# Last stage of a four-stage transformer kernel: output weight split in an earlier stage, attention output in two kept buffers, block 0 transposed tile by tile

**Trace summary.** One profiled execution on the slowest core, in us unless ns is written; L12 is line 12 of the kernel. 1 busy time (PEld: TensorE's weight loads), 2 busy tenths in 40 slices (PEclk: granted clock), 3 DMA queues, 4 the chain that ended last, 5 costly groups with the idle time before them and its releaser, 6 DMA issues. The chain is left out here.

```text
span 2456.7 us, 45629 instructions
## 1 busy us (share of the span) xinstructions
PE 2304.2 (94%) x14725; PEld 1679.1 (68%) x14725; DVE 1610.5 (66%) x2869; ACT 1262.4 (51%) x2202; POOL 1170.4 (48%) x705
## 2 busy tenths in 40 slices
PE   6599989879999999999999999779999999999999
PEld 1367667656666666666666666457787787877887
DVE  6456556468889888898988889555444444444443
ACT  2134333368888888888888888532211212112121
POOL 4333332189998998899879988111000010000100
PEclk9699999989999999999999999889999999999999
DMA  6378888899999999999999999242201211011100
GB/s 231 107 263 304 285 286 285 304 405 356 329 331 372 331 331 330 371 328 332 340 344 351 336 340 328 68 132 74 78 26 64 67 40 56 30 64 61 46 34 18
DMA packets 242873, 539.06 MB, mean 219 GB/s; under 512 B 29805, under 2 KB 83053, under 8 KB 242810
## 3 DMA queue, kind: packets, MB, share of 16 engines
q1 hardware_dynamic: 232312, 525.35, 60.2%
q10 hardware_dynamic: 10498, 12.94, 1.6%
HBM read 420.73 MB, written 117.47 MB: 219 GB/s over the span
## 5 line engine op out<-in xcount | busy, mean ns | idle before, releaser
L987 POOL TENSOR_TENSOR b_bias<-b_bias,b_mask 128x1024 f32<-128x1024 f32 x448 | 946.1, 2151 | 149.3 <-DMA b_mask<-mask_scratch 76.3
L1084 ACT ACTIVATE b_prob<-b_bias,b_negmax 128x1024 f32<-128x1024 f32 x512 | 588.4, 1149 | 99.2 <-DVE b_negmax L1146 96.0
L1146 DVE CUSTOM_DVE_ANT_0 b_bias<-b_p_s,b_bias 128x1024 f32<-128x1024 f32 x512 | 619.9, 1211 | 28.3 <-POOL b_bias L987 16.8
L1155 DVE COPY b_probt<-b_p_tb 128x512 f32<-128x512 f32 x512 | 352.6, 689 | 100.6 <-PE b_p_tb L1023 100.6
L1494 ACT ACTIVATE f_act_f<-f_p_h,f_b 128x512 f32<-128x512 f32 x128 | 87.2, 686 | 579.9 <-PE f_p_h L1407 579.9
L1005 PE MATMUL b_p_s<-b_key,b_q 128*128 128x512 f32 x1024 | 366.4, 439 | 19.8 <-DMA b_q<-q_scratch 14.5
L1355 POOL TENSOR_TENSOR f_yb<-f_y,f_b 128x512 f32<-128x512 f32 x32 | 41.2, 1287 | 714.4 <-DVE f_y L1522 705.8
L1023 PEld LDWEIGHTS b_p_ta<-k_ident,b_prob 128*128 128x128 f32 x2048 | 235.8, 141 | 132.2 <-issue 81.1
L1023 PE MATMUL b_p_ta<-k_ident,b_prob 128*128 128x128 f32 x2048 | 315.4, 277 | 8.8 <-ACT b_probt L1093 3.6
L1023 PE MATMUL b_p_tb<-k_ident,b_prob 128*128 128x128 f32 x2048 | 322.4, 280 | 0.0
L1093 ACT ACTIVATE b_probt<-b_p_ta 128x512 f32<-128x512 f32 x512 | 298.9, 584 | 18.2 <-PE b_p_ta L1023 9.1
(11 more groups left out here) (199 smaller groups left out, 2830.0 us busy)
## 6 DMA issues: line engine op xcount, KB each, us to landing
b_bias<-in_fside_Bx16xSxS SPq DMA_DIRECT2D x512, 512.0 KB, 5.4
b_key<-k_scratch SPq DMA_DIRECT2D x64, 512.0 KB, 5.8
b_q<-q_scratch SPq DMA_DIRECT2D x64, 512.0 KB, 6.7
q_scratch<-a_out_hi SPq DMA_DIRECT2D x64, 256.0 KB, 2.4
q_scratch<-a_out_lo SPq DMA_DIRECT2D x64, 256.0 KB, 2.4
k_scratch<-a_out_hi SPq DMA_DIRECT2D x64, 256.0 KB, 3.9
k_scratch<-a_out_lo SPq DMA_DIRECT2D x64, 256.0 KB, 3.4
c_xin<-in_x SPq DMA_DIRECT2D x4, 2048.0 KB, 13.1
```

The lines of the kernel that those rows point to most:

```text
L987: pool.tensor_tensor(bias[:, buf, :], bias[:, buf, :], mask[:, r, :], ALU.add).then_inc(masked, 1)
L1084: act.activation(prob[:, j % NPROB, :], bias[:, j % NBIAS, :], ACT.Exp, bias=negmax[:, h % 2, col:col + 1], scale=-1.0, accum_out=total[:, ...
L1146: dve.tensor_tensor_reduce(bias[:, j % NBIAS, :], p_s[j % 2][:, :], bias[:, j % NBIAS, :], -1.0, NO_KEY, ALU.add, ALU.min, negmax[:, h % 2 ...
L1155: dve.tensor_copy(probt[:, h % 2, r // 2, NKC // 2:NKC, t * P:(t + 1) * P], p_tb[j % 2][:, :].rearrange("p (c n) -> p c n", n=P)).then_inc ...
```

**Old kernel.**

| what | value |
|---|---|
| median of 3 runs | 2461.97 us |
| profiled execution, its own time | 2458.5 us |
| span of its trace | 2456.7 us |
| PE busy | 2304.2 us (94%) |
| VectorE / ScalarE / GpSimd busy | 66% / 51% / 48% |
| mean granted TensorE clock | 0.974 of full speed |

**Computes.**

```python
x = _ln(src) * (1.0 + scale) + shift
q, k, v = heads(x @ Wq + bq), heads(x @ Wk + bk), heads(x @ Wv + bv)
scores = einsum('bhqd,bhkd->bhqk', q / sqrt(32), k) + attention_bias
probs = softmax(where(src_mask, -inf, scores))
ctx = merge(einsum('bhqk,bhkd->bhqd', probs, v))
x = x + (ctx @ Wo + bo)                # last stage begins here
h = _ln(x) * g2 + beta2
u = h @ W1 + b1                        # 512 -> 2048
return x + (u * sigmoid(1.702 * u)) @ W2 + b2
```

**Change tried.**

- `Wo` is loaded once during the projections (1 MB, on the sync queue), split there by GpSimd after its last block, and kept on chip until the last stage; its four pieces drop out of the stream of weights.
- The attention output has two buffers that live as long as the kernel. The first two tiles of block 0 are loaded at the end of the attention stage's sync queue, ahead of that stage's last four stores; in the later blocks tiles 0 and 1 are loaded one block ahead.
- In block 0 the loads are reordered, normalization follows each tile, and each tile is transposed as soon as it is normalized into four banks (the accumulators of the down product, free at that time). ScalarE reads those banks for the high part, VectorE makes its own copy and the low part, and the first two up products run piece by piece behind them.
- `yb` takes over half of `ht_f` instead of having its own buffer, with waits that keep the two uses apart.

The core of the diff:

```diff
@@ projections @@
+            sp.dma_start(wo_raw[:, :, :], io["L1_cond_Wo"].rearrange("(c p) n -> p c n", p=P)).then_inc(wo_in, 16)
...
+            pool.wait_ge(wo_in, 16)
+            pool.tensor_copy(keep["wo"][0][:, :, :], wo_raw[:, :, :]).then_inc(wo_hi, 1)
+            pool.wait_ge(wo_hi, 1)
+            pool.tensor_tensor(keep["wo"][1][:, :, :], wo_raw[:, :, :], keep["wo"][0][:, :, :].bitcast(F32), ALU.subtract).then_inc(wo_lo, 1)
...
@@ attention, end of the sync queue @@
+            for i in range(2):
+                sp.wait_ge(ctx_out[i], 16 * HG * HG // 2)
+            for t in range(2):
+                load_context(sp, scratch, keep, 0, t)
             for h in range(HG):
...
@@ before feed_forward @@
+def load_context(sp, scratch, keep, n, t):
+
+
+    ctx_blk = scratch["ctx"].rearrange("(b g h) (f w d) (t q) -> b f w t h d g q", g=KC, h=HG, f=2, w=2, t=2)
+    for h in range(HG):
+        sp.dma_start(keep["cx"][t % 2][h * HD:(h + 1) * HD, :, :],
+                     ctx_blk[n // 2, n % 2, t // 2, t % 2, h]).then_inc(keep["cx_in"][t % 2], 16)
...
@@ feed_forward @@
-        cx = k.sb("cx", [P, KC, P])
...
-        yb = k.sb("yb", [P, D])
...
+        yb = ht_f[:, 1, :]
...
-        pieces = [(wo_v[c], wo, (c, slice(0, D))) for c in range(KC)]
-        pieces += [(w1_v[0, c], w1, (c, slice(0, D))) for c in range(KC)]
+        pieces = [(w1_v[0, c], w1, (c, slice(0, D))) for c in range(KC)]
...
+                at_least(sp, cx_set, NT * n + t - 1)
+                load_context(sp, scratch, keep, n, t)
...
-            load_pieces(0, KC)
-            load_cx(0, 0)
             load_y(0)
-            sp.dma_start(b1[:, 0, :], io["L1_cond_b1"].rearrange("(f p) -> p f", p=P)).then_inc(small_in, 16)
+            load_pieces(0, FIRST)
             sp.dma_start(g2[:, :], io["L1_cond_g2"].rearrange("(c p) -> p c", p=P)).then_inc(small_in, 16)
             sp.dma_start(beta2[:, :], io["L1_cond_beta2"].rearrange("(c p) -> p c", p=P)).then_inc(small_in, 16)
-            sp.dma_start(b2[:, :], io["L1_cond_b2"].partition_broadcast(P)).then_inc(small_in, 16)
-            for t in range(1, NT):
+            sp.dma_start(b1[:, 0, :], io["L1_cond_b1"].rearrange("(f p) -> p f", p=P)).then_inc(small_in, 16)
+            sp.dma_start(b2[:, :], io["L1_cond_b2"].partition_broadcast(P)).then_inc(b2_in, 16)
+            for t in range(2, NT):
                 load_cx(0, t)
-                load_pieces(KC + t - 1, KC + t)
-                if t >= 2:
-                    store_yb(0, t - 2)
+                load_pieces(FIRST + t - 2, FIRST + t - 1)
+                store_yb(0, t - 2)
             for t in range(NT - 2, NT):
+                load_cx(1, t - 2)
                 store_yb(0, t)
-            load_pieces(FIRST - 1, FIRST)
...
+            pool.wait_ge(b2_in, 16)
...
+                    if t == 0:
+                        at_least(pool, lo_set, KC * n)
...
+            def transpose_first():
+
+                for t in range(NT):
+                    pe.wait_ge(ln_set, t + 1)
+                    for c in range(KC):
+                        last = pe.transpose(p_o[c][:, t * P:(t + 1) * P], y[:, t, c * P:(c + 1) * P], keep["ident"][:, :])
+                        if t == NT - 1:
+                            last.then_inc(t_ps, 1)
+
+            def up_first():
+
+                for part in (ht_hi, ht_lo):
+                    for f in range(2):
+                        cols = slice(f * P, (f + 1) * P)
+                        for c in range(KC):
+                            pe.wait_ge(hi_set if part is ht_hi else lo_set, c + 1)
+                            if part is ht_hi:
+                                pe.wait_ge(w_lo, c + 1)
+                                pe.matmul(p_h[f][:, :], w1[0][:, c, cols], ht_hi[:, c, :], start=c == 0, stop=False)
+                                pe.matmul(p_h[f][:, :], w1[1][:, c, cols], ht_hi[:, c, :], start=False, stop=False)
+                            else:
+                                last = pe.matmul(p_h[f][:, :], w1[0][:, c, cols], ht_lo[:, c, :], start=False, stop=c == KC - 1)
+                        if part is ht_lo:
+                            last.then_inc(up_ps, 1)
...
-                for c in range(KC):
-                    transpose(n, c)
+                transpose_first()
+                up_first()
 
             def slot(m, last):
-                up(m, 0)
-                up(m, 1)
+                if not (isinstance(m, int) and m == 0):
+                    up(m, 0)
+                    up(m, 1)
...
+                if c == 1:
+                    act.wait_ge(yb_out, 16 * NT * (n + 1))
...
-                cut(0, KC)
                 for t in range(NT):
                     high_cx(n, t)
-                cut(KC, FIRST)
-                act.wait_ge(small_in, 64)
+                    cut(t, t + 1)
+                act.wait_ge(small_in, 48)
                 act.activation(b1[:, 1, :], b1[:, 0, :], ACT.Copy, scale=1.702).then_inc(b1_set, 1)
                 act.wait_ge(b1_set, 1)
                 for c in range(KC):
-                    normed(n, c)
+                    act.wait_ge(t_ps, c + 1)
+                    act.activation(ht_hi[:, c, :], p_o[c][:, :], ACT.Identity, scale=g2[:, c:c + 1], bias=beta2[:, c:c + 1]).then_inc(hi_set, 1)
...
-                cut(0, KC)
                 for t in range(NT):
                     low_cx(n, t)
+                    cut(t, t + 1)
                     if t:
                         attended(n, t - 1)
+                    if t > 1:
+                        normalize(n, t - 2)
+                normalize(n, NT - 2)
                 attended(n, NT - 1)
-                for t in range(NT):
-                    normalize(n, t)
-                cut(KC, FIRST)
-                dve.wait_ge(small_in, 64)
+                normalize(n, NT - 1)
+                dve.wait_ge(small_in, 48)
                 for c in range(KC):
+                    dve.wait_ge(t_ps, c + 1)
+                    dve.wait_ge(hi_set, c + 1)
+                    at_least(dve, lo_set, c - 1)
+                    if c == 1:
+                        dve.wait_ge(yb_out, 16 * NT)
+                    dve.tensor_scalar(ht_f[:, c % 2, :], p_o[c][:, :], g2[:, c:c + 1], beta2[:, c:c + 1], ALU.mult, ALU.add).then_inc(htf_set, 1)
                     low(n, c)
```

More of the change, by code:

```diff
@@ L476, in projections @@
         x = k.sb("x", [P, NT, D])
+        wo_raw = k.sb("wo_raw", [P, KC, D])
         xt = k.sb("xt", [P, KC, TB])
@@ L510, in projections @@
         out_ps, qk_act, qk_lo, v_set, bq_set, mask_set = (k.sem(n) for n in ("out_ps", "qk_act", "qk_lo", "v_set", "bq_set", "mask_set"))
+        wo_in, wo_hi, wo_lo = k.sem("wo_in"), k.sem("wo_hi"), k.sem("wo_lo")
         ctx.callback(k.close)
@@ L1198, in feed_forward @@
         k = Scope(nc, ctx, "f_")
-        wo = [k.sb(f"wo{i}", [P, KC, D], F32R) for i in range(2)]
+        wo, cx, cx_in = keep["wo"], keep["cx"], keep["cx_in"]
         w1 = [k.sb(f"w1{i}", [P, KC, FF], F32R) for i in range(2)]
         w2 = [k.sb(f"w2{i}", [P, FC, D], F32R) for i in range(2)]
-        cx = k.sb("cx", [P, KC, P])
         cx_hi = k.sb("cx_hi", [P, 2, KC, P], F32R)
@@ L1225, in feed_forward @@
         t_bank = p_f + p_h
-        w_in, small_in, cx_in, y_in, yb_out, yb_in, o_out = (
-            k.sems("w_in", NT), k.sem("small_in"), k.sem("cx_in"), k.sem("y_in"), k.sem("yb_out"), k.sems("yb_in", NT), k.sems("o_out", NT))
+        w_in, small_in, b2_in, y_in, yb_out, yb_in, o_out = (
+            k.sems("w_in", NT), k.sem("small_in"), k.sem("b2_in"), k.sem("y_in"), k.sem("yb_out"), k.sems("yb_in", NT), k.sems("o_out", NT))
         w_hi, w_lo, b1_set, cx_hi_set, cx_set, proj_ps, y_set, bn_set, stats_set, eps_set, rstd_set = (
@@ L1233, in feed_forward @@
                                "act_lo_set", "down_ps", "out_ps", "o_set"))
+        k.taken.extend(cx_in)
         ctx.callback(k.close)
         block = ctx.enter_context(nc.Block())
-        wo_v = io["L1_cond_Wo"].rearrange("(c p) n -> c p n", p=P)
         w1_v = io["L1_cond_W1"].rearrange("(c p) (g n) -> g c p n", p=P, n=D)
         w2_v = io["L1_cond_W2"].rearrange("(f p) n -> f p n", p=P)
-        pieces = [(wo_v[c], wo, (c, slice(0, D))) for c in range(KC)]
-        pieces += [(w1_v[0, c], w1, (c, slice(0, D))) for c in range(KC)]
+        pieces = [(w1_v[0, c], w1, (c, slice(0, D))) for c in range(KC)]
         FIRST = len(pieces)
@@ L1258, in feed_forward @@
         out_blk = out.rearrange("b (n t p) d -> (b n) t p d", t=NT, p=P)
-        ctx_blk = scratch["ctx"].rearrange("(b g h) (f w d) (t q) -> b f w t h d g q", g=KC, h=HG, f=2, w=2, t=2)
         def slots(eng, front, slot):
@@ L1274, in load_cx @@
             def load_cx(n, t):
-                at_least(sp, cx_set, NT * n + t)
-                for h in range(HG):
-                    sp.dma_start(cx[h * HD:(h + 1) * HD, :, :], ctx_blk[n // 2, n % 2, t // 2, t % 2, h]).then_inc(cx_in, 16)
+                at_least(sp, cx_set, NT * n + t - 1)
```

(53 more changed lines are left out.)

**After the run.** Run time went down by 1.1%.

The changed kernel takes 2435.19 us (median of 4 runs, 2429.28 to 2441.03) against 2462.54 us before (4 runs too); ratio 0.9894, 95% interval 0.9864 to 0.9923, so 19 to 33 us less.

A forecast was written before the change was run, and what follows sets the result against it. TensorE was taken as the limit in the steady blocks, counted as no gain; 14 us off the front, perhaps 1 lost to the Wo load and 2 back from the clock made minus 15: 2447 us, 2438 to 2456 (8 in 10).

The forecast's parts named there:

- The steady blocks: Blocks after block 0: TensorE busy 103.3 of 105 us, so two context buffers give at most a microsecond each; counted nothing.
- The hand-over: From last attention output to first up product, 47.6 us before the change: together 14 us off.
- terms of 5, 4 to 5 and 4: Hand-over: normalization ends 5 us earlier; transposing and splitting take about 4 of 8 to 9 us; overlap gives some 4.
- The first projection: Start of the hand-over: with Wo and first context tile on chip, it starts near 1578 instead of 1584.85, 7 us earlier.
- The chain of `yb` adds: Hand-over: four GpSimd adds of 1.26 us, one buffer, each waiting for the store before it (8.6 us); stays serial.
- normalization of the last tile: Hand-over, behind the yb adds: ends perhaps 5 us earlier.
- Transposing by tile, splitting on two engines and overlapping the first up products: Hand-over after normalization: transposing and splitting take about 4 of 8 to 9 us; overlapping up products gives some 4 more.
- A warmer clock: Block 0: a warmer clock gives 2 us back.
- the load of `Wo` delays the projections: Projections, ahead of the last stage: the Wo load delays them by perhaps 1 us.

**Why the prediction was wrong: the steady blocks had a stall, and it was counted as nothing.**

The direction was right; the time fell out of the range because a term was left out.

**The steady blocks.** The prediction said that TensorE is the limit there, that two context buffers can give at most a microsecond a block, and counted zero. This was the step that failed: the row it rested on, 103.3 us busy in a window of 105, already showed 1.7 us idle a block, and six blocks of it are 10 us. The six blocks in fact gave 11.7 us (626.28 to 614.60), 10.1 of idle time and 1.6 of busy time for the same 2690 products. Where the idle time came from, the timeline of the kernel before shows (start, length, engine, line, [idle before <- releaser]):

```profile
1845.83 1.09 PE L1407 MATMUL f_p_h<-f_ht_lo,f_w 128*128 128x512 f32 x4
...
1852.13 0.63 ACT L1466 ACTIVATE f_cx_hi<-f_cx 128x512 fp32r<-128x512 f32 x1 [7.16 <-DMA f_cx<-ctx_scratch]
...
1852.67 1.25 ACT L1494 ACTIVATE f_act_f<-f_p_h,f_b 128x512 f32<-128x512 f32 x2
...
1853.40 0.74 DVE L1562 SCALAR_TENSOR_TENSOR f_act_f<-f_p_h,f_b,f_act_f 128x512 f32<-128x512 f32 x1
...
1854.20 2.14 PE L1407 MATMUL f_p_h<-f_ht_hi,f_w 128*128 128x512 f32 x8 [1.67 <-DVE f_act_f L1562]
```

The second up product was done at 1846.9, but ScalarE got to its sigmoid only at 1852.67: ahead of it in ScalarE's queue stood the split of the next block's first context tile, and that tile's load had gone into the sync queue behind the stores of the block before and the load of `y`. The fourth up product needs the bank that this sigmoid and the VectorE step behind it empty, so TensorE idled 1.67 us. The Trainium skill, page "PSUM — Partial Sum Buffer", section "Engine vs sequencer instructions", says that ScalarE's queue is strictly first in, first out; the sigmoid that waited 5.8 us with its input ready agrees. In the changed kernel the tile is there and the same place reads:

```profile
1832.52 0.69 ACT L1541 ACTIVATE f_act_f<-f_p_h,f_b 128x512 f32<-128x512 f32 x1 [3.39 <-PE f_p_h L1451]
1833.11 0.62 ACT L1511 ACTIVATE f_cx_hi<-k_cx 128x512 fp32r<-128x512 f32 x1
...
1835.20 0.69 ACT L1541 ACTIVATE f_act_f<-f_p_h,f_b 128x512 f32<-128x512 f32 x1 [1.47 <-PE f_p_h L1451]
```

The split now takes 0.62 us right behind the first sigmoid, and TensorE shows no idle time in six blocks: 614.60 us, all busy. The cause is the time of the load, not the second buffer. With nothing changed in the kernel before but that one load issued a block earlier, into its single buffer, the six blocks took 614.59 us and the kernel 14.5 us less (2445.45 against 2459.93). With the loads made late again in the changed kernel, both buffers kept, the stall came back (1.79 us) and the kernel took 2448.68 us, 13.5 more than the changed kernel.

**The hand-over.** The prediction took 14 us off it (terms of 5, 4 to 5 and 4), and the traces show 14.6 (47.58 to 32.95 us): right in sum, less so in its parts. Times here count from the last attention output.
- The first projection was to start 7 us earlier, with `Wo` and the first context tile on chip. It did (11.81 to 4.79 us), yet most of it bought nothing. With `Wo` loaded and split in the last stage again, the first projection was 6.1 us later and the first up product 0.7 us; that kernel took 2434.44 us, as much as the changed kernel. So the early `Wo` gives no time that these runs can tell, as long as the context tiles come early.
- The chain of `yb` adds was to stay serial, each add waiting for the store before it, and normalization of the last tile to end 5 us earlier. The end came 7.5 us earlier (38.98 to 31.50 us), and no add waits for a store any more: the first waits for the load of `b2` (15.6 us), the other three for `y`, 6.4 us in all. What holds these three is the third context tile. Its load stands in the one sync queue behind the issue of `b2`, which takes 4.17 us there; TensorE waits 4.2 us for the tile, and `y` of the second tile, projected by 15.1 us, comes at 19.7 us, behind the split of the third in VectorE's queue. With `Wo` back in the stage the normalization ended at 32.32 us, with block 0's first two context tiles loaded in the stage at 35.38, with both at 37.37: the two early loads together give 5.9 of the 7.5 us.
- Transposing by tile, splitting on two engines and overlapping the first up products was to take about 8 us out of the stretch behind that. It fell by 7.2 us (8.60 to 1.45). With the transposes by column put back it was 6.16, so the new order in pieces gives 4.7 us. The other 2.4 are a wait that the prediction did not name. In the kernel before, the transposes began at 1612.07, but ScalarE came to its first copy 3.65 us later, because the split of a piece of W1, for whose load it waited, stood ahead in its queue:

```profile
1614.95 0.63 ACT L1460 ACTIVATE f_w<-f_o 128x512 fp32r<-128x512 f32 x1 [9.51 <-DMA f_o<-in_L_cond_W]
...
1615.72 0.78 ACT L1472 ACTIVATE f_ht_f<-f_p_f,f_beta,f_g 128x512 f32<-128x512 f32 x1
```

In the changed kernel with the transposes by column they began at 1604.51, the pieces of W1 had been split by then, and the same copy came 1.21 us later:

```profile
1605.72 0.78 ACT L1518 ACTIVATE f_ht_f<-f_p_f,f_beta,f_g 128x512 f32<-128x512 f32 x1 [9.99 <-PE f_p_f L1408]
```

**Block 0 and the stages ahead.** A warmer clock was to give 2 us back in block 0. The traces do not show it: block 0 took 2.8 us more, at a granted clock of 0.92 against 0.95. The same block-0 work took 115.1 us at 0.97 with `Wo` in the last stage, so this is the clock of one execution and not work that was added. That the load of `Wo` delays the projections by 1 us stays open: the last attention output came 2.2 us later in this trace. In the four traces with the early load it came at 1573.2 to 1575.2 us, in three without it at 1572.1 to 1573.0, but in a fourth without it, whose code up to there is that of the kernel before, at 1564.5.

**The main cause of the measured gain**, then, is two things of like size: about 15 us of hand-over, and 11.7 us of steady blocks (1.9 us in each of six) that one load issued a block earlier gives by itself. Of the hand-over, by one trace of each kernel, 5.9 us belong to the two early loads, 4.7 to transposing in pieces and 2.4 to W1 split earlier; the 1.6 left were not run apart. Had the second been counted, the forecast would have been 2435 us, where the median lies. That it would have hit so closely is partly luck: the medians differ by 27.4 us, but the two traces by 21.4.

**What to carry to other kernels.**

An idle time of 1 to 2% on the engine that sets the pace, repeated in every block, is a term of the sum: find the wait behind it before calling the loop full. Where an engine works its queue in order, look at what stands ahead of the critical operation; here a side task waiting for a late load held back the sigmoid, and issuing that load one block earlier cured it without another buffer. A first operation that starts earlier can be worth nothing by itself: follow the chain to the next thing that is waited for (here the load of a bias and of a later tile, behind other issues of the same queue) before counting the gain.

**What the runs showed of the hardware.**

A short stall can cost more than its length, and does not always. In the changed kernel with the loads of the first two context tiles of each block made late again, TensorE stood idle once in each of six steady blocks. Behind the second of these stalls, of 1.79 us, the eight products that followed took 2.99 us, where 2.14 is what they take behind a stall at full clock; over 4.55 us the granted clock was 0.62, so for most of them it was at 1.2 GHz, the lower of its two levels (the other is 2.4). The first three stalls (2.00, 1.79 and 1.79 us) were followed by such a fall, and their blocks took 106.0 to 106.3 us. The last three (1.56, 1.73 and 1.40 us) were not, and their blocks took 104.1 to 104.4. In the kernel before, none of six stalls of 1.57 to 1.80 us at the same place was followed by a fall, and its blocks took 104.3 to 104.5. So the length of the stall does not decide it alone; what else does, no run here shows.
